# The last stage's steps in a new order on four engines, and two loads issued later

## The diff under test

The lists of POOL, ACT, PE and DVE for the last stage are written in another order with other lags. `p2_sd` for pairs 6 and 7 moves from ahead of PE's list into it, as does `shared` on DVE; one wait of `x2t` falls away. SP issues the load of `lnw` only when the second pair's tile 1 has been summed (`cmb[1]` at 2), and the load of the last context rows after that.

```diff
@@ SP
+            sp.wait_ge(yc3, NG)
+            sp.wait_ge(cmb[1], 2)
+            sp.dma_start(lnw, a["lnw"].to_broadcast([P, I])).then_inc(c_lnw, 16)
             for h in range(2):
                 sp.wait_ge(su2[h], NP)
             sp.dma_start(ctx_all[:, 2 * NSH:NT, :], cv[:, 2 * NSH:NT, :]).then_inc(c_ctx2, 16)
-            sp.wait_ge(yc3, NG)
-            sp.dma_start(lnw, a["lnw"].to_broadcast([P, I])).then_inc(c_lnw, 16)
@@ POOL
             run_steps(pl, NP, [
-                (2, power_shift(nv4, ve, rs, sh, rs4)), (3, power_shift(nv5, vex, rsx, shx, rs5)),
-                (1, rows(1, 1)), (5, h_rstd), (1, rows(1, 0)), (0, rows(0, 1)), (0, rows(0, 0))])
+                (1, rows(1, 0)), (5, h_rstd), (0, rows(0, 0)), (0, rows(0, 1)), (1, rows(1, 1)),
+                (1, power_shift(nv4, ve, rs, sh, rs4)), (2, power_shift(nv5, vex, rsx, shx, rs5))])
@@ ACT
             run_steps(act, NP, [
-                (3, sumsq(0)), (5, copy_hqT(2)), (1, exps), (2, copy_xqT), (5, copy_hqT(3)), (4, hquant(0)),
-                (1, copy_pT), (1, load_table(ACT.Silu, 1)), (2, silu(0)), (3, sumsq(1)), (4, copy_hqT(0)),
-                (4, hquant(1)), (0, x2n), (2, silu(1)), (0, copy_x2T), (1, x3_norm), (4, copy_hqT(1)),
-                (0, load_table(ACT.Exp, 0))])
+                (1, copy_x2T), (3, silu(1)), (5, copy_hqT(2)), (1, load_table(ACT.Exp, 0)), (1, exps), (2, copy_xqT),
+                (4, hquant(0)), (1, copy_pT), (5, copy_hqT(3)), (3, sumsq(0)), (1, load_table(ACT.Silu, 1)),
+                (2, silu(0)), (4, copy_hqT(0)), (3, sumsq(1)), (4, hquant(1)), (0, x2n), (1, x3_norm),
+                (4, copy_hqT(1))])
@@ PE
-            for n in range(NSH, NP):
+            def late_down(i, s):
                 for tt in (1, 0):
-                    p2_sd(tt)(Item(n), n % 2)
+                    p2_sd(tt)(i, s)
...
-                hold(pe, (xn4, 2 * (i.c + 1)), (pc4, i.c), (qT5, i.c - 1))
+                hold(pe, (xn4, 2 * (i.c + 1)), (pc4, i.c))
...
             run_steps(pe, NP, [
-                (1, rows_sum(1)), (2, read), (5, hqt(0)), (3, project(1, 0, (hd[1], 0))),
-                (3, project(0, 1, (sl[0], 1))), (0, rows_sum(0)), (1, x2t), (5, hqt(1)),
-                (3, project(1, 1, (hd[0], 1))), (1, score), (6, down(1, (sl[1], 4))), (5, hqt(2)),
-                (5, down(0, (sl[1], 3))), (2, xqt), (5, hqt(3)), (1, pt),
-                (2, project(0, 0, (sl[1], 0), (fo[0], -2), (fo[1], -3)))])
+                (4, project(1, 1, (hd[0], 1))), (6, hqt(2)), (2, score), (3, xqt), (6, down(0, (sl[1], 3))),
+                (6, hqt(3)), (2, pt), (1, rows_sum(1)), (2, read), (-5, some(late_down, NSH, NP)),
+                (3, project(0, 0, (sl[1], 0), (fo[0], -2))), (5, hqt(0)), (3, project(1, 0, (hd[1], 0))),
+                (6, down(1, (sl[0], 4))), (5, hqt(1)), (0, rows_sum(0)),
+                (3, project(0, 1, (sl[0], 1), (fo[1], -2))), (1, x2t)])
@@ DVE
             run_steps(dve, NP, [
-                (6, hscale), (0, weight_diag(0)), (2, row_stats(0)), (7, final(0)), (5, h_(1)), (5, hw_(0)),
-                (2, combine(1)), (2, row_stats(1)), (2, x2_var), (3, x3), (3, x3_var), (0, weight_diag(1)), (4, h_(0)), (1, combine(0)),
-                (5, hw_(1)), (3, x3_absmax), (3, x_scale), (2, smax), (3, x3_quant), (7, final(1)), (1, late_shared)])
+                (8, final(0)), (3, row_stats(0)), (-2, some(shared, NSH, NP)), (6, hw_(0)), (3, combine(1)),
+                (3, row_stats(1)), (3, x2_var), (4, x3), (4, x3_var), (5, h_(0)), (8, final(1)), (1, weight_diag(1)),
+                (6, hw_(1)), (2, combine(0)), (4, x3_absmax), (4, x_scale), (0, weight_diag(0)), (4, x3_quant),
+                (3, smax), (6, hscale), (5, h_(1))])
```

More of the change, by code:

```diff
@@ L570, in _ @@
             run_steps(pl, NP, [
-                (2, power_shift(nv4, ve, rs, sh, rs4)), (3, power_shift(nv5, vex, rsx, shx, rs5)),
-                (1, rows(1, 1)), (5, h_rstd), (1, rows(1, 0)), (0, rows(0, 1)), (0, rows(0, 0))])
+                (1, rows(1, 0)), (5, h_rstd), (0, rows(0, 0)), (0, rows(0, 1)), (0, rows(1, 1)),
+                (1, power_shift(nv4, ve, rs, sh, rs4)), (2, power_shift(nv5, vex, rsx, shx, rs5))])
         @block.scalar
@@ L1327, in _ @@
             x3_var = var_eps(lambda i: [(x34, 8 * (i.c + 1))], xn5, mvx, vex, shx, nv5)
-            def late_shared(i, s):
-                if 1 <= i.c < 1 + NP - NSH:
-                    shared(Item(NSH + i.c - 1), s)
             def smax(i, s):
```

## The computation

```python
# L0_ffn, its end: each token sums the rows that its 4 experts gave, weighted, and a shared MLP
gathered = ye[e_flat, jnp.minimum(pos, CAP - 1)]
gathered = jnp.where(valid[:, None], gathered, 0.0) * topk_w.reshape(-1)[:, None]
routed = gathered.reshape(T, K, D).sum(axis=1).reshape(B, S, D)
...
x = x + jnp.tanh(g_ffn[0]) * (routed + shared)
# L1_xattn: attention over the context, keys and values are the context itself
hidden_states = _layernorm(x)
scores = jnp.where(memory_mask[:, None, :], einsum('bsd,bmd->bsm', hidden_states, memory_tokens) * scale, neg_inf)
x = x + jnp.tanh(g_xattn[1]) * einsum('bsm,bmd->bsd', softmax(scores), memory_tokens)
# L1_ffn: int8-quantised activations, ternary weights, an RMS norm with weight ln_weight inside
x = _layernorm(x)
h = jax.nn.silu(bit_linear(x, w_gate)) * bit_linear(x, w_up)
h = rms_norm(h, ln_weight)
x_out = x_in + jnp.tanh(g_ffn[1]) * bit_linear(h, w_down)
```

## The kernel as it stood

| | us |
|---|---|
| median of the 3 timed runs shown | 392.93 |
| lowest and highest of them | 390.05, 393.08 |
| the profiled execution, first to last instruction | 397.7 |
| of it, from the last stage's first gather to the end | 187.2 |

### Profiler output for the unedited kernel

One profiled execution on the slowest core, in us unless ns is written; L12 is line 12 of the kernel. 1 busy time (PEld: TensorE's weight loads), 2 busy tenths in 40 slices (PEclk: granted clock), 3 DMA queues, 4 the chain that ended last, 5 costly groups with the idle time before them and its releaser, 6 DMA issues.

```text
span 397.7 us, 6356 instructions
## 1 busy us (share of the span) xinstructions
PE 312.6 (79%) x1876; PEld 242.4 (61%) x1876; DVE 274.7 (69%) x908; ACT 221.4 (56%) x394; POOL 171.2 (43%) x278
## 2 busy tenths in 40 slices
PE   1699899789999987487799648679697978677755
PEld 1488788577788866476688436446364656453333
DVE  1782349999989974267771234387979899998961
ACT  1121454544463473244446043575879889999973
POOL 4430134333422127566506575756767587212000
PEclk9999999999999999899999978696878999999988
DMA  7999100000018026479635321312112131100101
GB/s 200 366 434 421 58 27 28 28 28 27 28 31 340 0 85 171 90 146 190 194 122 164 111 66 42 92 42 80 51 57 66 47 106 52 51 26 3 53 26 55
DMA packets 22803, 41.82 MB, mean 105 GB/s; under 512 B 3631, under 2 KB 18417, under 8 KB 22129
## 3 DMA queue, kind: packets, MB, share of 16 engines
q1 hardware_dynamic: 15920, 26.72, 18.2%
q0 software_dynamic: 4672, 12.59, 13.1%
q10 hardware_dynamic: 2176, 2.10, 1.7%
HBM read 33.01 MB, written 8.39 MB: 104 GB/s over the span
## 4 chain that ended last, share of the span: by engine, by line
PE 37%; DVE 17%; issue 16%; ACT 12%; POOL 7%; DMA 6%; another core or an unknown queue 4%; SPq 1%; POOLq 0%; ACTq 0%; DVEq 0%
PE psum L757 32%; POOL big L547 4%; DMA big<-ye_dram,dst_all 3%; ACT dnT L578 3%; DMA x_all<-in_x_dram 2%; PE psum L905 1%; ACT L744 1%; PE psum L781 1%; ACT rh L578 1%; POOL rsx L557 1%; DVE bn L1061 1%; DVE bnx L1137 1%; ACT upT L714 1%; DVE ck L1242 1%
## 5 line engine op out<-in xcount | busy, mean ns | idle before, releaser
L547 POOL DMA_INDIRECT big<-ye_dram,dst_all x64 | 67.8, 1060 | 35.4 <-issue 20.2
L757 PE MATMUL psum<-big 128*128 128x256 f32 x128 | 38.6, 456 | 7.5 <-DMA big<-ye_dram,dst_all 3.5
L528 POOL DMA_INDIRECT big<-xn_dram,tix x32 | 32.7, 1023 | 18.2 <-issue 8.3
L757 PE MATMUL psum<-q_w,rh 128*128 128x512 bf16 x128 | 35.0, 408 | 6.1 <-DVE upT L1379 4.3
L757 PEld LDWEIGHTS psum<-big 128*128 128x128 f32 x128 | 28.6, 231 | 17.9 <-DMA big<-ye_dram,dst_all 9.6
L1306 DVE TENSOR_TENSOR x_all<-psum,x_all 128x256 f32<-128x256 f32 x16 | 6.7, 422 | 33.6 <-remote 14.8
L757 PE MATMUL psum<-ctx_all,shup 128*128 128x256 f32 x128 | 29.5, 383 | 0.0
L578 ACT ACTIVATE dnT<-psum,q_down 128x512 bf16<-128x512 f32 x32 | 21.8, 680 | 8.0 <-PE psum L757 7.9
L578 ACT ACTIVATE xnT<-psum 128x512 f32<-128x512 f32 x24 | 14.3, 596 | 20.3 <-remote 7.7
L757 PEld LDWEIGHTS psum<-ctx_all,shup 128*128 128x128 f32 x128 | 23.7, 190 | 3.0
L578 ACT ACTIVATE big<-psum 128x512 f32<-128x512 f32 x16 | 9.5, 596 | 27.4 <-PE psum L781 17.6
(11 more groups left out here) (208 smaller groups left out, 846.9 us busy)
## 6 DMA issues: line engine op xcount, KB each, us to landing
upT<-in_upT_dram SPq DMA_DIRECT2D x1, 4096.0 KB, 16.4
dnT<-in_dnT_dram SPq DMA_DIRECT2D x1, 4096.0 KB, 26.0
ye_dram<-rh SPq DMA_DIRECT2D x16, 256.0 KB
ctxT_all<-in_ctxT_dram ACTq DMA_DIRECT2D x8, 256.0 KB, 8.5
x_all<-in_x_dram SPq DMA_DIRECT2D x8, 256.0 KB, 9.6
xn_dram<-xn SPq DMA_DIRECT2D x8, 256.0 KB, 2.1
out_dram<-x_all SPq DMA_DIRECT2D x8, 256.0 KB, 2.2
ctx_all<-in_ctx_dram SPq DMA_DIRECT2D x1, 1536.0 KB
```

The source lines that it names most:

```text
L528: pl.indirect_dma_start(out=xe[:, q, e, :], out_offset=None, in_=xn_dram[:, :], in_offset=bass.IndirectOffsetOnAxis(ap=tix[:, 2 * i.c + e: ...
L547: pl.indirect_dma_start(out=gath[:, s, t * TOPK + k, :], out_offset=None, in_=ye_dram[:, :], in_offset=bass.IndirectOffsetOnAxis(ap=dst_al ...
L757: return pe.matmul(o, l, r, start=first, stop=last, skip_group_check=True)
```

## On the chip

Change in run time: -1.3%.

The changed kernel takes 386.22 us (median of 4 runs, 385.23 to 386.86) against 393.00 (390.05 to 393.50) for the kernel before: a ratio of 0.9874, 95% interval 0.9824 to 0.9924. It is 1.3% faster. The forecast of 430 us, in a range of 416 to 442, is wrong in its sign.

A forecast was written before the change was run, and what follows sets the result against it. POOL's ring of gathers, wait and powers was taken to bound the early turns; the new list would expose the wait: 3.9 + 32 + 0.7 + 0 = +37 us on the 392.93 median, 430 us, range 416 to 442.

The forecast's parts named there:

- The two gathers of `rows(1, 1)` and the first power have the same lag, 1: they belong to the same pair.: POOL's new list: the first power waits, uncovered, for the gather right ahead of it, 5.84 to 7.20 us a turn.
- +32 us in turns 2 to 7: POOL's turns 2 to 7: new waits of 40.5 us against old ones of 8.2, net +32 (27 to 35).
- +3.9 in turn 1: POOL's turn 1: first power at 233.0 instead of 229.09, 3.9 us later (2.6 at the short wait).
- Not slower: the wait is not for the pair just gathered: Rival on POOL's ring: the power's sum is already done, turns about 16.1 us, -4.5, 388 us; chance 0.02.
- Should that cover be gone, a turn is at least ACT's 16.09: Last-stage turns: without POOL's ring as cover, ACT's 16.09 us is the least a turn can take.
- cost nothing by themselves: The new lists of PE, ACT and DVE in the last stage: no cost of their own.
- with POOL's ring for cover: POOL's turn of 20.5 to 23.7 us leaves ACT's 16.09 and DVE's 15.65 us 4 us and more.
- this stretch would stay within 6 us: From pair 7's first power to the end: about 53 us follow; a change over 6 us would refute the forecast.
- both ready: POOL's turn 7 before the change: its two powers took 3.68 us without waiting; now 4.40, +0.7.
- The two rules: Skill rules: issue DMA early, wait late (taken as broken; alone +16 or 409); clock falls after idleness (+41 or 434).
- the mixture that I preferred: PE's tile-1 sums in turns 2 to 7: waits of 7.20 us in four turns and 5.84 in two, giving 430.
- if turns stay under 19 us: Refutation test on POOL's turns, which were forecast to last 20.5 to 24 us.

The follow-up runs named there:

- e1: The changed kernel with lag 1 instead of 0 for rows(1, 1) in POOL's list, the list the prediction costed; 434.93 us, ratio 1.1024.
- e4: The kernel before, unchanged, run once more for a second trace; 393.58 us, ratio 1.0018.
- e7: The changed kernel with ACT's sumsq over 512 of 1024 columns; 387.88 us, ratio 0.9912.
- e10: The changed kernel with the second part of DVE's hw_ (a row's largest magnitude) over 512 of 1024 columns; 382.93 us, ratio 0.9807.
- e11: The changed kernel with both sumsq on ACT and the largest magnitude on DVE over 512 of 1024 columns; 378.45 us, ratio 0.9687.
- e3: The kernel before with POOL's new list and nothing else; 389.23 us, ratio 0.9875.
- e2: The changed kernel with POOL's old list; PE, ACT, DVE and SP as changed; 395.46 us, ratio 1.0052.
- e5: The changed kernel with SP's loads of lnw and the last context rows at their old place; 385.20 us, ratio 0.9856.
- e6: The changed kernel with the shared MLP of pairs 6 and 7 ahead of PE's list again; 389.69 us, ratio 0.9896.
- e9: The changed kernel with rows(1, 1) at lag 1 ahead of rows(0, 1), two gathers between last tile-1 gather and power; 415.95 us, ratio 1.0600.

## Looking back

### Why the prediction was wrong

**The step that failed** is the one on POOL's list, in "The change part by part": "The two gathers of `rows(1, 1)` and the first power have the same lag, 1: they belong to the same pair." In the changed kernel `rows(1, 1)` has lag 0 and gathers for the next pair. The power of pair t-1 then waits for the second gather of `rows(1, 0)`, behind which six gathers stand. All that followed from it, +32 us in turns 2 to 7 and +3.9 in turn 1, was the price of another program; e1, which is that program, shows the price: 7.2 us in every turn, turns 2 to 7 of 135.1 us together (34.0 more than in the earlier trace rows), a turn 1 of 24.47 us, 4.0 more than there, and 434.93 us in all. That turn 1 came out near +3.9 is luck, since the 229.09 it was reckoned from held the 3.27 us of idle that e4 lacks; against e4's turn 1 of 17.48 us it is 7.0 longer.

**The rival that came true** is "Not slower: the wait is not for the pair just gathered", which I gave 0.02. Its condition, that the wait behind `rows(1, 1)` be under 2 us, holds: it is nothing in turns 1 to 4 and 0.50 to 1.16 in turns 5 to 7. Its price, -4.5 us (388), is short of the -6.8 measured (393.00 to 386.22), and its working was off in two places that partly cancel. I took ACT's 16.09 us as the floor of every turn. In turns 2 to 4 the second power's wait shrinks as well (0.88, none and 0.51 us, for 1.55 or 1.56 before), and ACT is busy for only 5.63 to 11.82 us, so they fell to 13 to 14. On the other side, I put nothing down for the last stretch, which grew by 2.5 us.

**Where the rest of the 11 us went.** Each of turns 2 to 4 gained 2.7 to 3.6 us, and turns 5 to 7 together 1.2. In turns 6 and 7, with the pipeline full, DVE needs 16.4 us a turn with next to no wait, as e7, e10 and e11 show, and POOL waits 2.05 us of each for DVE (0.50 and 1.55 ahead of its two powers). Turn 5, 17.03 us at a clock of 0.80, was not taken apart. This much the prediction had: "Should that cover be gone, a turn is at least ACT's 16.09". It is DVE that comes first, at 16.4 us, with ACT next at 15.8 to 16.0 (e10).

**That the other three lists "cost nothing by themselves"** holds for their sum, and by another way than "with POOL's ring for cover". Against e3, the changed kernel wins 4.5 us in turns 2 to 4 (40.3 against 44.8) and loses 1.4 in turns 5 to 7 (49.8 against 48.4) and 1.9 behind the last power. Part of the 4.5 goes with the clock: it was 0.78 and 0.77 in e3's turns 2 and 3 and 1.00 after, and e10, whose cut is not yet at work there (its first shortened instruction starts at 260.13), takes 14.54 us for turn 3 at 0.77. The last stretch is 53.2 to 54.0 us in the kernels with the old ACT, PE and DVE lists (before, e3, e4) at clocks of 0.85 to 0.94, and 55.9 to 56.3 in five with the new ones (after, e2, e5, e6, e9) at 0.81 to 0.83. But e1 has the new lists too, and its last stretch is shorter than all of these:

```profile
381.58:433.90 52.32, 32.14 (x241) 20.62 (x239) 39.49 (x83) 44.55 (x67) 8.93 (x14) 0.97 0.09 31
```

So the new lists do not by themselves lengthen it; the longer stretch goes with the lower clock, and why that was lower is not shown. The claim that this stretch would stay within 6 us held.

**Two readings of the trace were off** beside that, with little weight. The 17.3 us of the earlier trace rows hold the 3.27 of turn 1 already (3.27 + 1.90 + 1.94 + 1.74 + 1.02 + 1.61 + 5.84), so "17.3 + 3.3" counts these twice. And in turn 7 the two powers were not "both ready": the second stood behind 1.20 us of idle.

**The two rules.** I held the Trainium skill's "DMA: Bandwidth & Descriptors", section "Rules for kernel authors", against the change. The rule, to issue early and wait late, holds in the table of e9, 7.20 to 0 us with growing distance; the changed kernel follows it, and it was the reading of the list that had it broken. In e1 all eight tile-1 sums take 3.68 to 3.78 us, seven of them behind 5.22 to 7.14 us of PE's idle and the last behind 0.50; the tile-0 sums of turns 2 to 8, with no idle printed ahead of them, take 1.89 to 1.97. From the Trainium skill's "TensorE: Matmul & The Clock Gate", Part 1, by which the clock falls after idleness, I had worked out 434 us for this list with every tile-1 sum at 1.2 GHz. The seven agree with it, and e1's 434.93 is nearer to it than the 430 of the mixture that I preferred; but the earlier trace rows have a sum of 3.78 us behind 0.44 us of idle alone, so idle right ahead of a sum is not shown to be the only cause.

**What the profile was to show**: waits of 5.8 to 7.3 us in eight turns and turns over 20.5 us. It was wrong "if turns stay under 19 us", and turns 2 to 8 do. e1 shows what was named: 7.12 to 7.27 us in eight turns, and pair 7's first power at 381.58, where I had said near 381.

### What to carry to other kernels

In a list of steps with lags, write down for one turn which pair each entry serves, and check the entry that decides against the program itself: here one digit was worth some 45 us by the ratios of e1 and the changed kernel, and 49 by their two traces. Then count what stands in the in-order queue between a transfer and the wait for what comes of it; when that work is at least as long as the chain, the wait is free. Before pricing the gain, put down for each turn apart which engine is next, since turns in which a pipeline fills can gain more than its full turns do: here 3.3 us each against 0.4, or 1.8 against 0.9 with POOL's list alone (e3), whose early turns ran at a lower clock.

### What the hardware showed that I had not expected

- PE's granted clock changed in stretches that do about the same work: 1.00 in turns 2 to 4 of the changed kernel (turn 3: 10.53 us of PE in 13.06), 0.79 to 0.80 in the earlier trace rows, and 0.77 in e3, whose turn 3 has POOL's new list and 10.91 us of PE in 14.84. At the upper level, 2.4 GHz, a sum of the same eight matmuls takes 1.96 us (turn 3 after), at the lower, 1.2 GHz, 3.78 (e1); values between occur too, as 2.45 in that turn of e3. What brought the upper level about in the changed kernel is not shown. The window of turn 3 in e3:

```profile
241.98:256.82 14.84, 10.91 (x48) 7.50 (x48) 9.39 (x29) 9.72 (x18) 10.30 (x13) 0.77 0.26 72
```

- The chain behind a gather is 7.1 to 7.3 us in every turn of e1, whatever else the engines do. In the last turn of the changed kernel it is 8.35 (320.59, the end of the gather issued at 319.58, to 328.94), though its sum takes 1.96 us: PE begins the sum 3.60 us behind the gather's end, without idle ahead of it, and DVE comes to it 1.28 us after its end (326.15 to 327.43), busy with other pairs' steps.
- The issue of a gather on POOL mostly takes 0.99 to 1.18 us and the next follows 0.30 later, but a few take longer: in turns 7 and 8 of the changed kernel the first one takes 1.57 us at 300.76 and 2.11 at 317.17.
